# Three one-pass fp32r products in place of f32 for the down product of a mixture of experts

## The edit

The turned w2 is split into a high part (ScalarE's copy to fp32r) and a low part (VectorE's difference), which makes the stored weights of an expert 2132 columns wide in place of 1748. The gated inner rows go to `hid`, ScalarE copies them to `hhi`, VectorE subtracts to `hlo`, and the down product is low by high, high by low and high by high. The first half of down moves from behind up chunk 0 to behind up chunk 1, the second from behind chunk 1 to behind chunk 2. `passed` and `leap` now share memory with `w1n` and `w3n`.

```diff
-        WROW = 4 * HF + NF * P
+        WROW = 4 * HF + 2 * NF * P
...
                         sp.wait_ge(r["wT_high"], 3 * (e + 1))
-                        sp.wait_ge(r["wT_split"], 2 * (e + 1))
+                        sp.wait_ge(r["wT_split"], 3 * (e + 1))
...
                     def low_weights(e, k):
                         dve.wait_ge(r["wT_high"], 3 * e + k + 1)
+                        if k == 2:
+                            down_, low_ = 4 * HF, 4 * HF + NF * P
+                            v.tensor_tensor(wT[:, low_:low_ + (NF - 1) * P], SIDE["weights", e, k][:, 0:(NF - 1) * P],
+                                            wT[:, down_:down_ + (NF - 1) * P].bitcast(F32), ALU.subtract)
...
                     def down(g, j0, j1):
                         if j0 == 0:
-                            pe.wait_ge(m["hid_ready"], NF * (g + 1))
+                            pe.wait_ge(m["hid_low"], NF * (g + 1))
...
                         for j in range(j0, j1):
                             for f, (f0, n) in enumerate(FCH):
-                                last = t.matmul(bank[4 + g % 2][:, j * P:(j + 1) * P], hT[0:n, g % 2, f, j * P:(j + 1) * P],
-                                                wg[0:n, g % NB, low2 + f * P:low2 + (f + 1) * P].bitcast(F32),
-                                                start=(f == 0), stop=(f == NF - 1))
+                                last = mm3(bank[4 + g % 2][:, j * P:(j + 1) * P], [h_[0:n, g % 2, f, j * P:(j + 1) * P] for h_ in (hhi, hlo)],
+                                           [wg[0:n, g % NB, w_ + f * P:w_ + (f + 1) * P] for w_ in (high2, low2)],
+                                           f == 0, f == NF - 1)
...
                     for g in range(NG):
                         up(g, 0)
+                        up(g, 1)
                         if g:
                             down(g - 1, 0, 2)
-                        up(g, 1)
+                        up(g, 2)
                         if g:
                             down(g - 1, 2, 4)
-                        up(g, 2)
...
+                    def high_hidden(g, f):
+                        n = FCH[f][1]
+                        act.wait_ge(m["hid_ready"], NF * g + f + 1)
+                        if g >= 2:
+                            act.wait_ge(m["down_ready"], g - 1)
+                        a_.activation(hhi[0:n, g % 2, f, :], hid[0:n, g % 2, f, :], ACT.Copy).then_inc(m["hid_high"], 1)
...
                     for g in range(NG):
-                        for f in range(NF):
-                            silu(g, f)
+                        silu(g, 0)
+                        if g:
+                            high_hidden(g - 1, 2)
+                        silu(g, 1)
+                        high_hidden(g, 0)
+                        silu(g, 2)
+                        high_hidden(g, 1)
...
+                    def low_hidden(g, f):
+                        n = FCH[f][1]
+                        dve.wait_ge(m["hid_high"], NF * g + f + 1)
+                        v.tensor_tensor(hlo[0:n, g % 2, f, :], hid[0:n, g % 2, f, :], hhi[0:n, g % 2, f, :].bitcast(F32), ALU.subtract
+                                        ).then_inc(m["hid_low"], 1)
...
                     for g in range(NG):
                         hidden(g, 0)
+                        if g:
+                            low_hidden(g - 1, 2)
                         hidden(g, 1)
+                        low_hidden(g, 0)
+                        hidden(g, 2)
+                        low_hidden(g, 1)
                         if g:
                             weigh(g - 1)
-                        hidden(g, 2)
```

More of the change, by code:

```diff
@@ L1141, in hybrid_kernel @@
             skip = sb2("skip", [P, E])
-            passed = sb2("passed", [P, NG, E])
-            leap = sb2("leap", [P, NG, E])
             row_f = sb2("row_f", [P, NG])
@@ L1148, in hybrid_kernel @@
             w2n = sb2("w2n", [P, HF])
+            passed = w1n[:, :, :].rearrange("p f c -> p (f c)")[:, 0:NG * E].rearrange("p (g e) -> p g e", e=E)
+            leap = w3n[:, :, :].rearrange("p f c -> p (f c)")[:, 0:NG * E].rearrange("p (g e) -> p g e", e=E)
             wT = sb2("wT", [P, WROW], F32R)
@@ L1492, in turn_weights @@
                     def turn_weights(e, k):
-                        to = side_bank(r["wT_split"], 2 * e + k + 1) if k < 2 else side_bank(r["wT_high"], 3 * e + 3)
+                        to = side_bank(r["wT_split"], 3 * e + k + 1)
                         pe.wait_ge(r["wn_in"], 80 * (e + 1))
@@ L1588, in high_weights @@
                         else:
-                            low_ = 4 * HF
-                            s_.activation(wT[:, low_:low_ + (NF - 1) * P].bitcast(F32), source[:, 0:(NF - 1) * P], ACT.Copy)
-                            s_.activation(wT[0:LASTF, low_ + (NF - 1) * P:low_ + NF * P].bitcast(F32),
+                            down_ = 4 * HF
+                            s_.activation(wT[:, down_:down_ + (NF - 1) * P], source[:, 0:(NF - 1) * P], ACT.Copy)
+                            s_.activation(wT[0:LASTF, down_ + (NF - 1) * P:down_ + NF * P],
                                           source[0:LASTF, (NF - 1) * P:NF * P], ACT.Copy).then_inc(r["wT_high"], 1)
@@ L1788, in low_weights @@
                         dve.wait_ge(r["wT_high"], 3 * e + k + 1)
+                        if k == 2:
+                            down_, low_ = 4 * HF, 4 * HF + NF * P
+                            v.tensor_tensor(wT[:, low_:low_ + (NF - 1) * P], SIDE["weights", e, k][:, 0:(NF - 1) * P],
+                                            wT[:, down_:down_ + (NF - 1) * P].bitcast(F32), ALU.subtract)
+                            v.tensor_tensor(wT[0:LASTF, low_ + (NF - 1) * P:low_ + NF * P], SIDE["weights", e, k][0:LASTF, (NF - 1) * P:NF * P],
+                                            wT[0:LASTF, down_ + (NF - 1) * P:down_ + NF * P].bitcast(F32), ALU.subtract
+                                            ).then_inc(r["wT_split"], 1)
+                            return
                         v.tensor_tensor(wT[:, (2 * k + 1) * HF:(2 * k + 2) * HF], SIDE["weights", e, k][:, 0:HF],
@@ L1965, in _ @@
                         last_routing(g, p)
-                        if is_pair(g) and g % PAIRS == PAIRS - 1 and p in WEIGHTS_AT and WEIGHTS_AT[p] < 2:
+                        if is_pair(g) and g % PAIRS == PAIRS - 1 and p in WEIGHTS_AT:
                             low_weights(g // PAIRS, WEIGHTS_AT[p])
                     dve.wait_ge(r["counts_ready"], 1)
+                    dve.wait_ge(r["wT_made"], 3 * E)
                     total = bank[3][:, 0:E]
@@ L2000, in hybrid_kernel @@
             act1 = sb4("act1", [P, 2, GS])
-            hT = sb4("hT", [P, 2, NF, GS])
+            hid = sb4("hid", [P, 2, NF, GS])
+            hhi = sb4("hhi", [P, 2, NF, GS], F32R)
+            hlo = sb4("hlo", [P, 2, NF, GS], F32R)
             yg = sb4("yg", [P, NB, 4, P])
-            m = {n: sem(n) for n in """x_turned x_high x_low up_ready silu_ready hid_ready down_ready down_drained""".split()}
+            m = {n: sem(n) for n in """x_turned x_high x_low up_ready silu_ready hid_ready hid_high hid_low down_ready down_drained""".split()}
             x_in = [sem(f"xg{u}_in") for u in range(NX)]
@@ L2006, in hybrid_kernel @@
             y_out = [sem(f"yg{u}_out") for u in range(NB)]
-            low2 = 4 * HF
+            high2, low2 = 4 * HF, 4 * HF + NF * P
             with nc.Block() as block:
@@ L2125, in _ @@
                     for g in range(NG):
-                        for f in range(NF):
-                            silu(g, f)
+                        silu(g, 0)
[5 more added lines that the diff above has]
+                        high_hidden(g, 1)
                         if g + 2 < NG:
                             high(g + 2)
+                    high_hidden(NG - 1, 2)
                 @block.vector
@@ L2144, in hidden @@
                         if g >= 2:
-                            dve.wait_ge(m["down_ready"], g - 1)
-                        v.tensor_tensor(hT[0:n, g % 2, f, :], act1[0:n, u % 2, :], bank[2 + u % 2][0:n, :], ALU.mult
+                            dve.wait_ge(m["hid_high"], NF * (g - 2) + f + 1)
+                        v.tensor_tensor(hid[0:n, g % 2, f, :], act1[0:n, u % 2, :], bank[2 + u % 2][0:n, :], ALU.mult
                                         ).then_inc(m["hid_ready"], 1)
+                    def low_hidden(g, f):
[3 more added lines that the diff above has]
+                                        ).then_inc(m["hid_low"], 1)
                     def weigh(g):
@@ L2160, in _ @@
                         hidden(g, 0)
+                        if g:
+                            low_hidden(g - 1, 2)
                         hidden(g, 1)
+                        low_hidden(g, 0)
+                        hidden(g, 2)
+                        low_hidden(g, 1)
                         if g:
                             weigh(g - 1)
-                        hidden(g, 2)
```

(1 more changed line is left out.)

## What the kernel has to compute

```python
N_EXPERTS = 8; TOP_K = 2            # B, T, C, E, H = (8, 1024, 128, 8, 341)
h1 = jnp.einsum('nc,ehc->neh', flat, w1)
h3 = jnp.einsum('nc,ehc->neh', flat, w3)
h = jax.nn.silu(h1) * h3
y = jnp.einsum('neh,ech->nec', h, w2)
out = jnp.einsum('ne,nec->nc', gates, y)
```

## Baseline

| | us |
|---|---|
| median of three runs | 2306.99 |
| lowest, highest | 2303.27, 2307.36 |
| span of the profiled execution | 2304.0 |
| PE busy | 2113.4 (92%) |
| DVE busy | 1663.2 (72%) |
| ACT busy | 1297.6 (56%) |
| POOL busy | 1525.8 (66%) |

### Profiler output for the unedited kernel

One profiled execution on the slowest core, in us unless ns is written; L12 is line 12 of the kernel. 1 busy time (PEld: TensorE's weight loads), 2 busy tenths in 40 slices (PEclk: granted clock), 3 DMA queues, 4 the chain that ended last, 5 costly groups with the idle time before them and its releaser, 6 DMA issues. The chain is left out here.

```text
span 2304.0 us, 39775 instructions
## 1 busy us (share of the span) xinstructions
PE 2113.4 (92%) x11828; PEld 1717.4 (75%) x11828; DVE 1663.2 (72%) x4276; ACT 1297.6 (56%) x2671; POOL 1525.8 (66%) x1446
## 2 busy tenths in 40 slices
PE   4699999999978999999999999999999994899993
PEld 2366666666756888888888888888888883788883
DVE  3789988898757777877877778778877784344444
ACT  3667676666414666666666666666666662333331
POOL 2678778877723666686785876867868767355551
PEclk9988999898968999999999999999999996999995
DMA  1960000000000001010010100100101001555545
GB/s 42 388 222 10 10 10 1 10 1 1 19 19 10 2 2 26 1 44 3 7 39 1 39 7 4 42 2 10 37 1 40 6 5 50 191 197 194 194 164 219
DMA packets 135401, 130.93 MB, mean 57 GB/s; under 512 B 82885, under 2 KB 101359, under 8 KB 135190
## 3 DMA queue, kind: packets, MB, share of 16 engines
q1 hardware_dynamic: 124950, 107.12, 15.2%
q0 software_dynamic: 9088, 17.07, 2.2%
q10 hardware_dynamic: 1152, 4.19, 0.4%
HBM read 64.78 MB, written 65.10 MB: 56 GB/s over the span
## 5 line engine op out<-in xcount | busy, mean ns | idle before, releaser
L1295 POOL TENSOR_TENSOR plo<-pf,phi 128x512 fp32r<-128x512 f32 (+1 forms) x640 | 751.9, 1186 | 339.0 <-ACT phi L1541 308.2
L1539 ACT ACTIVATE pf<-psum 128x512 f32<-128x512 f32 (+1 forms) x640 | 357.1, 558 | 411.5 <-PE psum L1372 309.3
L1541 ACT ACTIVATE phi<-psum 128x512 fp32r<-128x512 f32 (+1 forms) x640 | 355.1, 555 | 0.0
L1702 DVE CUSTOM_DVE_ANT_0 psum<-psum,ahead_wide 128x128 f32<-128x128 f32 (+3 forms) x512 | 246.8, 503 | 69.3 <-PE psum L1425 64.9
L1370 PE MATMUL psum<-phi,x_tok 128*128 128x512 f32 (+1 forms) x640 | 265.8, 415 | 2.9 <-POOL plo L1295 2.9
L2042 POOL DMA_INDIRECT chosen<-yg,xg x156 | 153.5, 984 | 152.8 <-DVE yg L2154 114.6
L1425 PE MATMUL psum<-xT,qT 128*128 128x512 f32 (+3 forms) x768 | 244.8, 347 | 4.2 <-DVE peak L1702 3.4
L1370 PE MATMUL psum<-qT,xT 128*128 128x512 f32 (+1 forms) x640 | 237.7, 371 | 2.0 <-ACT phi L1541 1.2
L1372 PE MATMUL psum<-phi,x_tok 128*128 128x512 f32 (+1 forms) x640 | 237.7, 371 | 0.0
L1371 PE MATMUL psum<-plo,x_tok 128*128 128x512 f32 (+1 forms) x640 | 237.7, 371 | 0.0
L1371 PE MATMUL psum<-qT,xT 128*128 128x512 f32 (+1 forms) x640 | 236.5, 369 | 0.0
(11 more groups left out here) (304 smaller groups left out, 5234.1 us busy)
## 6 DMA issues: line engine op xcount, KB each, us to landing
wg<-turned_w SPq DMA_DIRECT2D x39, 874.0 KB
routed<-empty SPq DMA_DIRECT2D x1, 34056.0 KB, 95.6
xg<-routed SPq DMA_DIRECT2D x39, 264.0 KB
qT<-nmax SPq DMA_DIRECT2D x512, 0.5 KB
y<-chosen SPq DMA_DIRECT2D x8, 1024.0 KB, 10.3
turned_w<-wT SPq DMA_DIRECT2D x8, 874.0 KB, 4.4
x_in_sb<-in_x SPq DMA_DIRECT2D x8, 512.0 KB, 3.4
out<-o_st ACTq DMA_DIRECT2D x8, 512.0 KB, 5.4
```

Source lines behind the costliest of these rows:

```text
L1295: g_.tensor_tensor(plo[:, T % RP, 0:n], pf[:, T % RF, 0:n], phi[:, T % RP, 0:n].bitcast(F32), ALU.subtract).then_inc(a["low_ready"], 1)
L1539: s_.activation(pf[:, T % RF, 0:n], bank[T % RS][:, 0:n], ACT.Exp)
L1541: s_.activation(phi[:, T % RP, 0:n], bank[T % RS][:, 0:n], ACT.Exp).then_inc(a["high_ready"], 1)
L1702: last = v.tensor_tensor_reduce(out=source[:, col:col + n], in0=source[:, col:col + n], in1=ahead_wide[:, HALF - n:HALF], scale=1.0, scala ...
```

## On the chip

Change in run time: +3.7%.

The kernel after takes 2391.91 us (median of four runs, 2387.05 to 2398.34), the kernel before 2305.73 us on the same chip: a ratio of 1.0372, with a 95% interval of 1.0352 to 1.0392, or 86.2 us more.

A forecast was written before the change was run, and what follows sets the result against it. The prediction took TensorE to bound the expert stage: 38 groups x (1.1 us of records + 1.1 us of wait) = 84, plus 2 at the end, made 2307 + 86 = 2393 us, range 2360 to 2420.

The forecast's parts named there:

- TensorE bounds the stage: Expert stage: TensorE is the limit, its weight loads and matmuls following with no gap, 7.30 us a group of 512 rows.
- One-pass records of 128 columns cost a weight load, 0.112 us, 4.0 us a group: Down product: each of 36 one-pass records waits for a 128-column weight load, 36 x 0.112 = 4.0 us a group.
- Rows 3: Profile rows the prediction cited: records of 32 columns come 0.11 us apart, each waiting for a 128-column weight load.
- The f32 down product cost 2.9 us, so the records add 1.1 us: Down before: 24 f32 records at 0.123 us, 2.9 us a group; the one-pass records take 1.1 us more.
- TensorE waits 1.1 us a group: Down waits for the third chunk's low part, there at about 2074.3; two up chunks are issued by 2073.2: 1.1 us.
- The sum, 2.2 us a group: Expert stage: 1.1 us of records plus 1.1 us of wait a group, over 38 groups 84 us.
- The end, 2 us: At the end: 2 us added to the 84 us of the 38 groups.
- Splits in attention and larger weight loads cost about nothing: Extra attention splits and 22% larger weight loads lie beside TensorE's work; given 1 us.
- The way to the other side: Down at 2.2 us a group, 0.7 less, and no low-part wait: 27 us won, 2280 us; chance of faster 0.04.

## Afterwards

### Why the prediction was right, and where its terms missed

The forecast was 2393 us, between 2360 and 2420, and the kernel after took 2391.91.

The main cause: at 128 moving columns a record of the down product costs TensorE 0.111 us, whether it is one of the two records of an f32 product or a one-pass fp32r product, and three one-pass products in place of one f32 product turn 24 records a group into 36. With the f32 product alone put back, the kernel took 2343.06 us in place of 2391.91. For the fp32r records the 0.111 us is the load of the 128 stationary columns: with the stationary operand cut to 64 columns (half of the output rows left out) and nothing else, they came 0.06 us apart and the kernel took 2321.75 us; with the operands swapped, so that half as many loads serve the same moving columns, it took 2317.81 us. For the f32 records it is not settled which of two equal costs it is: f32 records of only 32 moving columns in the state-space stage come 0.11 us apart too, as the load would have it, but those of 256 columns take 0.215 us, so 128 columns would by themselves take about 0.11 us (an estimate). The second cause is a wait of 0.79 us a group for the low part of the third chunk. With the f32 product back and the down product moved behind the third up chunk the kernel took 2313.57 us, against 2305.39 before.

The spacing of the fp32r records does not go by the rows of a chunk: in the kernel after, three records of 128 rows take 0.33 us (2107.13 to 2107.46) and three of 85 rows 0.33 us (2107.46 to 2107.79). For 64 stationary columns it is no more than 0.06 us.

- **TensorE bounds the stage.** Right: it had no idle time there before (50.00 us busy of 50), and the time followed its records and waits in every run.
- **One-pass records of 128 columns cost a weight load, 0.112 us, 4.0 us a group.** Right: two blocks of 2.06 us (2103.38 to 2105.44) and 1.96 us (2106.84 to 2108.80). Rows 3 by themselves show the spacing alone; that it comes from the load is shown for the fp32r records, by the 0.06 us at 64 stationary columns.
- **The f32 down product cost 2.9 us, so the records add 1.1 us.** The 1.1 was too small, since the 2.9 was too large. 0.123 us a record was read from a block of 12 weight loads of 1.54 us. Its first load ran ahead during the last 512-column up matmul, at 2071.85, and the first down matmul began at 2072.08. By the kernel after, the second load came about then, 0.23 us behind the first and not 0.11 (an estimate). (There such loads stand apart: they start at 2106.61, 2106.85 and 2106.95, and the first down matmul at 2106.84.) Where down starts after a wait the same block lasts 1.41 us, which is 0.111 us a record and 2.7 us a group. Putting f32 back took off 1.27 us a group.
- **TensorE waits 1.1 us a group.** Too large, by the same misreading. The low part came when it was expected, 3.67 us after the first load of the group (2099.71 to 2103.38; the forecast had 3.7). But the two up chunks last until 2102.59, 2.88 us, not 2.6: the 1.3 us for a chunk was the distance from its first load to the first load of down, which had run ahead. The wait is 0.79 us.
- **The sum, 2.2 us a group.** Measured 2.15 us. The two terms missed in opposite directions, by 0.2 and 0.3 us, so that the sum came out closer than its parts by luck: 1.27 and 0.79 make 2.06, and 0.09 us a group is not assigned.
- **The end, 2 us.** Too small, and given without a working: it was 5 us, 7.94 in place of 2.94. At the full clock 36 records of 0.111 us would be 4.0 us, 1.1 more than before (an estimate); the other 3.9 us came with the clock, which was granted at half (0.50) during the last down product and which the prediction had not thought of.
- **Splits in attention and larger weight loads cost about nothing** (1 us, which did not enter the sum). Right as far as the runs can tell: with them left in, and records and wait taken away, 8 us remain, and 0.24 us a group in the expert stage make 9. Of the 0.24 us, 0.17 is the wait of the third up chunk, which came with the new order of down. A few us in attention would not be seen, since the start of the expert stage scatters by 8 us.
- **The way to the other side: records spaced by their own 128 columns, and no wait, 2280 us.** It did not come: the records cost 0.111 us and the wait was there. With 256 moving columns a record costs 0.12 us for twice the columns, down took about 2.1 us a group, and the kernel 2317.81 us with the wait of 0.78 us left in (7.66 us a group, against 7.30 before). Whether it would be faster than before without that wait was not tried.

### What to carry to other kernels

Before you replace an f32 product by three fp32r ones, count records and look at the moving columns. At 128 columns three one-pass records cost 0.33 us and two f32 records 0.22: the f32 product was the cheaper one here. By the spacings in these traces, at 256 columns it would be 0.36 against 0.43 us, and at 512 columns 0.69 against 0.86 (estimates, without the splits and the waits that they bring; no run exchanged one for the other at these widths). So the change wants the wide operand as the moving one, and a wide moving operand by itself would not help f32: 12 f32 records of 256 columns would take 2.6 us a group where 24 of 128 took 2.7 (an estimate, not run). In a trace, price TensorE's records by the distance between the starts of matmuls, not by a block of weight loads whose first one ran ahead behind a long matmul.

### What the runs showed that was not expected

The down product of the last group is preceded by a wait of 1.4 us in the kernel before and after alike, but it ran at the full clock before (24 records in 2.94 us, granted clock 1.00) and at half after (36 records, 0.213 us apart, granted clock 0.50). With f32 put back and the wait in each group left in it ran slowly too, 24 records in 4.57 us, behind a wait of 1.86 us:

```profile
2287.48 4.57 PE L2096 MATMUL psum<-wg,hid 128*128 128x128 f32 x24 [1.86 <-DVE hlo L2177]
```

With f32 put back and down moved behind the third up chunk it took 2.94 us, as before:

```profile
2255.89 2.94 PE L2096 MATMUL psum<-wg,hid 128*128 128x128 f32 x24 [1.38 <-DVE hlo L2175]
```

With the one-pass products behind the third up chunk it began at full clock and fell in the middle (granted clock 0.99 from 2313.00 to 2314.70 and 0.50 from there to 2319.00; records 0.11 us apart until 2314.62, 0.21 from 2314.76 on):

```profile
2314.51 0.28 PE L2065 MATMUL psum<-wg,hhi 128*128 128x128 f32 x1
2314.62 0.35 PE L2066 MATMUL psum<-wg,hhi 128*128 128x128 f32 x1
2314.76 0.42 PE L2064 MATMUL psum<-wg,hlo 85*128 85x128 f32 x1
2314.98 0.41 PE L2065 MATMUL psum<-wg,hhi 85*128 85x128 f32 x1
```

A longer wait was not worse. With the operands swapped it was 2.13 us, and the records behind it came 0.12 us apart until 2267.93 and 0.21 from 2268.08 on; with 64 stationary columns it was 2.12 us, and the granted clock stayed at 1.00 through all 36 records. So the length of the wait alone does not decide what the clock does behind it; what decides it was not tried. In the steady stretch the waits of 0.79 us a group left the granted clock at 1.00.
